# The first layer's projection biases as products of a row of ones, with the rotation read from the bank

### What does this kernel compute?

```python
xn = rms_norm(x, rms_w)
q = (xn @ wq + bq).reshape(B, S, NUM_HEADS, HEAD_DIM)   # 16 heads of 16
k = (xn @ wk + bk).reshape(B, S, NUM_HEADS, HEAD_DIM)
v = (xn @ wv + bv).reshape(B, S, NUM_HEADS, HEAD_DIM)
q = apply_rope(q)      # pairs (even, odd) times cos and sin
k = apply_rope(k)
scores = einsum(q, k) / sqrt(HEAD_DIM)    # causal softmax, then @ v
```

### Which lines change?

A row of ones times the row of biases opens each accumulation of the first layer's projections, so the bank holds the biased values. VectorE rotates directly from the bank and frees it after two rotation products; ScalarE copies the values out and frees the value bank with a semaphore of its own. `False` is passed where the second layer uses the same helpers.

```diff
+        ones1 = sb("ones1", [1, P])
...
-            def project_qk(b, i, qk):
+            def project_qk(b, i, qk, biased):
+                if biased:
+                    pe.matmul(qk, ones1[:, :], bqkv_sb[0:1, 0:2 * D], start=True, stop=False)
                 for kt in range(KT):
                     pe.matmul(qk, XT[:, b, kt, i * P:(i + 1) * P], wq_sb[:, kt, 0:2 * D],
-                              start=(kt == 0), stop=(kt == KT - 1))
+                              start=(kt == 0 and not biased), stop=(kt == KT - 1))
...
-            def project_v(b, i, v):
+            def project_v(b, i, v, biased):
+                if biased:
+                    pe.matmul(v[:, 0:D], ones1[:, :], bqkv_sb[0:1, 2 * D:3 * D], start=True, stop=False)
...
+            pe.wait_ge(s_const, 1)
...
                 if kind == "v":
-                    project_v(n // TB, n % TB, bank(project_banks0(n)[1]))
+                    if n >= 2:
+                        pe.wait_ge(s_ve0, 1 if n == 2 else n)
+                    project_v(n // TB, n % TB, bank(project_banks0(n)[1]), True)
...
                     if n == 1:
                         pe.wait_ge(s_qkve, 2)
+                        pe.wait_ge(s_ve0, 2)
...
                 if kind == "parts":
+                    sc.wait_ge(s_qkv, n + 1)
+                    did(sc.activation(VA[:, n, :, 0:HD0], bank(project_banks0(n)[1])[:, 0:D].rearrange("p (h c) -> p h c", c=HD0),
+                                      ACT.Copy), s_ve0)
                     sc.wait_ge(s_ro, n + 1)
...
+            did(dv.memset(ones1[:, :], 1.0))
...
-                did(dv.tensor_tensor(VA[:, c, :, 0:HD0], bank(project_banks0(c)[1])[:, 0:D].rearrange("p (h c) -> p h c", c=HD0),
-                                     bqkv_sb[:, 2 * D:3 * D].rearrange("p (h c) -> p h c", c=HD0), ALU.add))
-                did(dv.tensor_tensor(QK[:, 0, :], bank(project_banks0(c)[0]), bqkv_sb[:, 0:2 * D], ALU.add), s_qkve)
-                settle()
                 if c >= 2:
                     dv.wait_ge(s_pad, c - 1)
-                pairs = QK[:, 0, :].rearrange("p (h f t) -> p h f t", f=ROT, t=2)
+                pairs = bank(project_banks0(c)[0]).rearrange("p (h f t) -> p h f t", f=ROT, t=2)
...
                 did(dv.tensor_tensor(ra, pairs[:, :, :, 0], bc(rope_sb[:, i, 0, :], 32), ALU.mult))
-                did(dv.tensor_tensor(rb, pairs[:, :, :, 1], bc(rope_sb[:, i, 1, :], 32), ALU.mult))
+                did(dv.tensor_tensor(rb, pairs[:, :, :, 1], bc(rope_sb[:, i, 1, :], 32), ALU.mult), s_qkve)
```

More of the change, by code:

```diff
@@ L355, in build @@
         s_qkve = sem("s_qkve")
+        s_ve0 = sem("s_ve0")
         s_ss = sem("s_ss")
@@ L722, in turn_tokens @@
                 mm.then_inc(s_xtps[b], 1)
-            def project_qk(b, i, qk):
+            def project_qk(b, i, qk, biased):
+                if biased:
+                    pe.matmul(qk, ones1[:, :], bqkv_sb[0:1, 0:2 * D], start=True, stop=False)
                 for kt in range(KT):
                     pe.matmul(qk, XT[:, b, kt, i * P:(i + 1) * P], wq_sb[:, kt, 0:2 * D],
-                              start=(kt == 0), stop=(kt == KT - 1))
-            def project_v(b, i, v):
+                              start=(kt == 0 and not biased), stop=(kt == KT - 1))
+            def project_v(b, i, v, biased):
+                if biased:
+                    pe.matmul(v[:, 0:D], ones1[:, :], bqkv_sb[0:1, 2 * D:3 * D], start=True, stop=False)
                 for kt in range(KT):
-                    mm = pe.matmul(v[:, 0:D], XT[:, b, kt, i * P:(i + 1) * P],
-                                   wq_sb[:, kt, 2 * D:3 * D], start=(kt == 0), stop=(kt == KT - 1))
+                    mm = pe.matmul(v[:, 0:D], XT[:, b, kt, i * P:(i + 1) * P], wq_sb[:, kt, 2 * D:3 * D],
+                                   start=(kt == 0 and not biased), stop=(kt == KT - 1))
                 mm.then_inc(s_qkv, 1)
@@ L900, in after0 @@
                             pe.wait_ge(s_tev, 2 * NT + 2 * c)
-                    project_qk(b, i, bank(6))
-                    project_v(b, i, bank(7))
+                    project_qk(b, i, bank(6), False)
+                    project_v(b, i, bank(7), False)
                 i = prep_tile(b, step, TURNED_AT)
@@ L996, in _ @@
                         pe.wait_ge(s_qkve, 1 if n == 2 else n)
-                    project_qk(n // TB, n % TB, bank(project_banks0(n)[0]))
+                    project_qk(n // TB, n % TB, bank(project_banks0(n)[0]), True)
                 if kind == "v":
-                    project_v(n // TB, n % TB, bank(project_banks0(n)[1]))
+                    if n >= 2:
+                        pe.wait_ge(s_ve0, 1 if n == 2 else n)
+                    project_v(n // TB, n % TB, bank(project_banks0(n)[1]), True)
                 if kind == "turn":
@@ L1019, in _ @@
             pe.wait_ge(s_qkve, NT)
+            pe.wait_ge(s_ve0, NT)
             pe.wait_ge(s_const, 2)
```

### Where does the old version spend its time?

One profiled execution on the slowest core, in us unless ns is written; L12 is line 12 of the kernel. 1 busy time (PEld: TensorE's weight loads), 2 busy tenths in 40 slices (PEclk: granted clock), 3 DMA queues, 4 the chain that ended last, 5 costly groups with the idle time before them and its releaser, 6 DMA issues.

```text
span 564.8 us, 9098 instructions
## 1 busy us (share of the span) xinstructions
PE 443.1 (78%) x2774; PEld 294.8 (52%) x2774; DVE 323.5 (57%) x1040; ACT 258.0 (46%) x543; POOL 183.0 (32%) x297
## 2 busy tenths in 40 slices
PE   1777576989879768568787696889794999999970
PEld 1443334444436345455343462535554999999860
DVE  5657676665261485823531643345687666666758
ACT  2322134344454514434564564542346777777404
POOL 6011011222132401211222322220005777778870
PEclk9998875555897779755998998799797999999995
DMA  7790010000000000000000030109962666656632
GB/s 230 250 349 16 1 56 2 0 2 1 1 1 0 2 0 20 0 2 0 1 1 0 2 111 1 39 1 342 381 207 56 185 190 192 190 187 188 185 107 93
DMA packets 37754, 50.72 MB, mean 90 GB/s; under 512 B 3664, under 2 KB 29264, under 8 KB 37712
## 3 DMA queue, kind: packets, MB, share of 16 engines
q1 hardware_dynamic: 33104, 37.60, 19.7%
q0 software_dynamic: 4608, 12.59, 8.3%
HBM read 31.30 MB, written 18.87 MB: 89 GB/s over the span
## 4 chain that ended last, share of the span: by engine, by line
PE 65%; DVE 20%; ACT 7%; issue 6%; DMA 1%; POOL 1%; SPq 0%; DVEq 0%; POOLq 0%; ACTq 0%
PE PSUM L783 11%; PE PSUM L1106 10%; PE PSUM L727 6%; PE PSUM L1093 5%; PE PSUM L797 4%; PE PSUM L755 3%; PE PSUM L733 3%; PE PSUM L1084 3%; PE PSUM L924 2%; PE PSUM L951 2%; DVE st L1408 2%; PE PSUM L943 2%; PE PSUM L856 2%; PE PSUM L870 1%; ACT PR L1174 1%
## 5 line engine op out<-in xcount | busy, mean ns | idle before, releaser
L1174 ACT ACTIVATE PR<-PSUM 128x1024 f32<-128x1024 f32 (+1 forms) x96 | 81.5, 880 | 75.1 <-PE PSUM L797 74.7
L650 POOL TENSOR_SCALAR_AFFINE_SELECT PR<-PR 128x256 f32<-128x256 f32 x128 | 51.6, 420 | 172.7 <-ACT PR L1174 171.8
L1499 DVE CUSTOM_DVE_ANT_0 XN<-PSUM,XN 128x128 f32<-128x128 f32 (+3 forms) x128 | 56.2, 488 | 37.5 <-PE PSUM L755 37.3
L783 PE MATMUL PSUM<-PR,VA 128*32 128x256 f32 (+3 forms) x512 | 61.7, 579 | 11.8 <-DVE XT L1549 9.8
L1106 PEld LDWEIGHTS PSUM<-QP,XT 128*128 128x128 f32 x512 | 68.5, 195 | 3.4 <-ACT QP L1363 0.2
L1106 PE MATMUL PSUM<-QP,XT 128*128 128x128 f32 x512 | 69.0, 279 | 0.0
L797 PE MATMUL PSUM<-QT,KTr 32*128 32x384 f32 (+7 forms) x256 | 47.7, 452 | 12.4 <-ACT PR L1174 9.9
L755 PE MATMUL PSUM<-KTr,QT 32*128 32x128 f32 (+3 forms) x128 | 39.2, 536 | 12.8 <-DVE mx L1499 12.3
L797 PEld LDWEIGHTS PSUM<-QT,KTr 32*128 32x128 f32 (+1 forms) x256 | 25.4, 232 | 45.0 <-issue 26.9
L517 POOL TENSOR_TENSOR QP<-QK,QP 128x128 f32<-128x128 f32 (+1 forms) x16 | 9.5, 593 | 118.6 <-ACT KP L505 67.4
L727 PE MATMUL PSUM<-wq_sb,XT 128*128 128x512 f32 x64 | 37.8, 720 | 6.5 <-DVE QK L1481 3.9
(11 more groups left out here) (258 smaller groups left out, 805.1 us busy)
## 6 DMA issues: line engine op xcount, KB each, us to landing
expert_outputs<-PR SPq DMA_DIRECT2D x1, 8192.0 KB, 26.1
arena<-in_wgu SPq DMA_DIRECT2D x4, 2048.0 KB, 15.8
expert_outputs<-QP SPq DMA_DIRECT2D x64, 128.0 KB
arena<-in_wd SPq DMA_DIRECT2D x2, 2048.0 KB, 17.7
wq_sb<-in_wqkv SPq DMA_DIRECT2D x2, 768.0 KB, 5.2
X<-in_x SPq DMA_DIRECT2D x2, 512.0 KB, 4.6
QP<-in_wsgu SPq DMA_DIRECT2D x1, 1024.0 KB, 5.6
tokens<-XN SPq DMA_DIRECT2D x2, 512.0 KB, 7.4
```

Source lines behind the costliest of these rows:

```text
L650: ins = pool.affine_select(diag, diag, [[0, 2], [1, P]], ALU.is_ge, 0.0, base=0, channel_multiplier=-1)
L783: mm = pe.matmul(o[32 * k:32 * k + 32, j * P:S], lhs, PR[:, (NCH * c + chunk) % PSLOTS, k, OFF[j]:OFF[j] + S - j * P], start=(j == 0), sto ...
L1174: did(sc.activation(PR[:, n % PSLOTS, 2 * half:2 * half + 2, 0:WIDTH[chunk]], PSUM[:, 2 * half:2 * half + 2, 0:WIDTH[chunk]], ACT.Exp, sca ...
L1499: did(dv.tensor_tensor_reduce(MSK[m % 2][:, 0:nk], o[:, 0:nk], MASKQ[:, S - nk:S], op0=ALU.add, op1=ALU.max, scale=1.0, scalar=NEG, accum_ ...
```

### How fast was the old version?

| | |
|---|---|
| median of 3 runs | 568.42 us (568.04 to 578.16) |
| profiled execution | 566.64 us, span 564.8 us |
| busy, whole span | PE 443.1 us (78%), DVE 323.5 (57%), ACT 258.0 (46%), POOL 183.0 (32%) |
| 15 to 92 us: L727, query and key projections | 22.1 us in 32 records |
| 15 to 92 us: L733, value projections | 9.8 us in 32 records |
| 15 to 92 us: L1481, bias add of queries and keys | 5.4 us in 8 |

### Faster or slower?

Change in run time: +2.7%.

The changed kernel took 586.64 us (median of 10 runs) against 568.23 us for the kernel before (10 runs). The ratio is 1.0272, 95% interval 1.0222 to 1.0323: slower by 2.7%.

A forecast was written before the change was run, and what follows sets the result against it. Neither engine alone sets the opening's pace: TensorE's time per tile is nearly all on the path, VectorE's only in places. 14.5 - 1.5 - 4.2 - 1.1 = about 7.7 us longer, 576 us, range 569 to 583.

The forecast's parts named there:

- The new products run like the old ones, at the clock levels of the old trace: First 92 us: TensorE's added products take 1.5 us per tile at full clock, up to about 2.6 at low.
- The products cost 13 us of the path: Opening's eight tiles: added TensorE products take 14.5 us, of which about 1.5 falls into idle time.
- VectorE's lighter part is worth 5.3 us: Opening: dropping two adds saves 4.2 us over the first and last three tiles, 1.1 in the other four.
- ScalarE has room for the copies, and reading the bank costs no more: Opening: ScalarE starts value copies while VectorE rotates; the rotation reads the bank at about its present price.
- The clock is the strongest way to the other side: From 92 to 146 us a fuller opening might keep the clock high: 570 or 564 us; faster by over 2%: 0.05.

### Why was the prediction wrong?

The forecast was 576 us, slower by 1.3%, with 569 to 583 as the range. The measured median was 586.64 us and the ratio 1.0272 (1.0222 to 1.0323). The direction was right by luck: it came from something that was not forecast, and without it the kernel would not have been measurably slower.

The main cause is TensorE's granted clock. The bias products contract over a single row, and with them in the opening (the first 91 us of the kernel before, in which eight tiles of 128 tokens are projected and rotated) the clock stays at its low level (1.2 GHz) through long stretches of full work. With the same products, columns and order, but 128 rows of which 127 hold zeros, the ratio to the kernel before was 0.9965 (0.9908 to 1.0022) and not 1.0272; the opening, which ended at 108.3 us with one row, ended at 87.5. That is 20.8 us for the number of rows alone in these two traces, and some 17 us by the two ratios. In the executions that these ratios rest on, the mean clock of the whole kernel was 0.822 to 0.829 with one row and 0.836 to 0.855 with 127 rows of zeros below it (0.817 to 0.847 in the three with 1/128 in every row). Not all of the 20.8 us is the clock: where both kernels ran at the full clock, one tile's products took 4.65 us with one row and 3.96 with 128. Over eight tiles that is about 5.5 us, by an estimate from these two numbers, so some 15 us are left for the clock.

The traces split the opening's 16.9 us into three parts. Without any bias product it ended at 81.4 us, 10.0 us earlier than the 91.4 of the kernel before. With the products over 128 rows it ended at 87.5, 6.1 us later again. With one row it ended at 108.3, another 20.8 later: -10.0 + 6.1 + 20.8 = 16.9. Each of these is read from single traces; by the ratios, times 568 us, the same parts are about -8.4, +6.4 and +17.4. After the opening no difference is left: in the next 54 us both kernels have 48.29 us of TensorE work at a clock of 0.50.

Point by point:

- **The new products run like the old ones, at the clock levels of the old trace.** This step failed. It priced them by neighbours of 128 rows, 1.5 us per tile at the full clock and up to 2.6 at the low one, and counted five tiles of eight as full; in the trace before, the query-key group took 1.88 to 1.98 us in three tiles and 2.71 to 3.78 in five. Behind idle time, at the full clock, the query-key product of one row took 1.12 us, as with 128 rows. Between other products it cost more: one tile took 4.65 us with both products of one row, 3.96 with 128 rows and 2.67 without them, so 1.98 us for one row and 1.29 for 128. And above all the clock changed for everything around it. From 40 to 66 us it fell from 0.87 to 0.57 while TensorE's busy time rose from 18.51 to 22.66 us, and the unchanged query-key products in the opening took 25.5 us with one row and 15.4 with 128.
- **The products cost 13 us of the path.** Too high for products of 128 rows, which cost 6.1 us, and too low for those of one row, which cost 26.9 in these traces (108.3 against 81.4) and some 24 by the ratios. With 128 rows they show 15.4 us of records there (10.1 and 5.3), but the old query-key products became cheaper by 4.4 us (15.4 against 19.8 without any bias product), as the mean clock of the opening rose from 0.90 to 0.95. So in these two traces the fuller opening did help the clock, when it was filled with 128 rows.
- **VectorE's lighter part is worth 5.3 us.** Of the right order: without the products the opening was 10.0 us shorter in the trace, and the whole kernel 8.4 us by the ratio (4.4 to 12.3). TensorE's 216 records in it took 51.27 us and not 55.32, so about 4 us of the gain, by an estimate from those two numbers, came from a better clock (0.90 against 0.84), and some 6 us are left for the adds, near the 5.3. Which waits gave these 6 us was not separated.
- **ScalarE has room for the copies, and reading the bank costs no more.** Right: a copy took 0.39 us, the first rotation product from the bank 0.42 us against 0.43 before, and with both of them alone the kernel was faster (0.9853, interval 0.9784 to 0.9923).
- **The clock is the strongest way to the other side.** The right thing was watched in the wrong place and with the wrong sign: a fuller opening was to raise the clock behind it. The low stretch after the opening stayed as it was, and the clock inside the opening fell.

The Trainium skill, page "TensorE: Matmul & The Clock Gate", section "Part 1: The HAM clock gate", puts the half clock down to idleness and the full clock to sustained activity of TensorE. This case's traces agree that the clock falls behind an idle gap: it was low when work began again behind a gap of 2.38 us, in the changed kernel and in the one with 128 rows alike. They also show a fall with less idle time: in the changed kernel the fourth tile's query-key group took 2.90 us and not 1.98, with no idle gap over 0.96 us in the 20 us before it, and with 128 rows and the same gap it kept the full clock and took 1.88. On the rise they add something: in the changed kernel 13.0 us without any idle time passed at 0.50, while the same instructions with 128 rows returned to the full clock. Being busy was not enough here, so the measurement decides. What in the products of one row does it was not separated: the 127 rows without work, or the time lost between products of one row and of 128 (the 4.65 us against 3.96).

### What carries over to other kernels?

A product that contracts over one row is not free filler for TensorE: besides its own time it can keep the granted clock low for the products around it. Where such a product is wanted, as for a bias, it can be filled up to 128 rows, with zeros in the weights of the others; here that took the ratio from 1.0272 to 0.9965 for one more small fill, as the biases lay in all 128 partitions already. That is as fast as the kernel before (interval 0.9908 to 1.0022) and not shown to be faster. When a change adds work to TensorE, compare the durations of its unchanged instructions in the two traces before looking for new waits.

### What was not expected?

- Rows count even when they hold zeros: 1/128 in all rows gave 1.0038 (0.9947 to 1.0129), and 1 in the first row with zeros below gave 0.9965 (0.9908 to 1.0022), while one row alone gave 1.0272.
- A busier TensorE was granted a lower clock: from 40 to 66 us, 22.66 us busy at 0.57 after the change, 18.51 us busy at 0.87 before it.
- In the first microseconds of the opening the granted clock is listed as 1.00 in both kernels, yet the changed kernel's first query-key group took 3.78 us there and its third 1.98. For that stretch the durations tell the level and the clock column does not, so means that begin at 15 us, as the 0.90 and 0.95 above, are somewhat too high.
